# A selective state-space scan turned around: states on partitions, channels side by side in chunks of 54 tokens

### What is the reference?

```python
delta = softplus(dr @ Wdt + bdt)          # [T, D]
A = -exp(A_log)                           # [D, N]
Bs = Bs * imp; Cs = Cs * imp              # [T, N]
def step(h, inputs):
    dt, bt, ct, xt = inputs
    dA = exp(dt[:, :, None] * A)
    h = dA * h + dt[:, :, None] * bt[:, None, :] * xt[:, :, None]
    y = sum(h * ct[:, None, :], axis=-1)
    return (h, y)
ssm_out = (y + x * Dp) @ Wout
x1 = x + 0.5 * attn_out + 0.5 * ssm_out
```

### What does the change do?

States lie on the partitions and channels side by side: a step is 8 channels of one chunk of 54 tokens (the last chunk has 26), 16 steps to a chunk and 10 chunks, 160 steps. Each channel has one more slot ahead of its tokens, whose decay is 0 and whose input is the state at the end of the chunk before, copied there by GpSimd, so one scan of 440 elements runs over 8 channels. TensorE makes the arguments `delta * A` from bf16 parts (three of each factor) as a product with 72 rows; delta and u are stored to DRAM chunk by chunk and loaded back, delta into block-diagonal tiles, u as rows broadcast to all partitions. The sum over states is one f32 matmul of TensorE per token, with C in one column of a 32-column tile, 512 of them. The chunk's states are kept whole in a large tile, two in turn.

```diff
+    CHUNK, BANKS, INPUTS, ROWS_IN = 54, 3, 4, 4
+    CHANNELS = 8
+    GROUPS_D = P // CHANNELS
+    HALF_GROUPS = GROUPS_D // 2
@@ TensorE
+                def arguments(s):
+                    c, g, n, _ = at_step(s)
+                    half, at = divmod(g, HALF_GROUPS)
+                    if s >= BANKS:
+                        pe.wait_ge(scanned, s - BANKS + 1)
+                    if at == 0:
+                        pe.wait_ge(delta_loaded[half], 16 * CHANNELS * (c + 1))
+                    nc.tensor.matmul(apart(decay(s), n)[:, :, 1:], A_blocks[0:BLOCK, g, :],
+                                     delta_blocks[0:BLOCK, half, :, at * n:(at + 1) * n], start=True, stop=True).then_inc(args_made, 1)
+
+                def sum_token(c, i):
+                    j, in_tile = divmod(begins[c] + i, P)
+                    k, r = divmod(in_tile, 4)
+                    at = SPREAD - 1 + SPREAD * i - k
+                    return nc.tensor.matmul(y_bank[SPREAD * r:SPREAD * (r + 1), j * P:(j + 1) * P], C_apart[:, at:at + SPREAD],
+                                            states(c)[:, :, i + 1], start=(k == 0), stop=(k == SPREAD - 1), tile_position=(0, SPREAD * r))
...
-                def spread_out(p):
...
-                def add(p):
...
+                for s, step in enumerate(steps):
+                    if s + 2 < STEPS:
+                        arguments(s + 2)
+                    for t in step:
                         scores(t + 1)
                         attend(t)
...
+                    for i in tokens_read(s):
+                        ins = sum_token(c, i)
...
+                pe.wait_ge(scanned, STEPS)
+                for i in range(lengths[-1]):
+                    ins = sum_token(CHUNKS - 1, i)
+                ins.then_inc(y_made, 1)
+                for j in range(NT):
+                    pe.wait_ge(y_copied, j + 1)
+                    nc.tensor.transpose(bank[j][:, 0:P], y_rows[:, j * P:(j + 1) * P], m.ident[:, :]).then_inc(y_turned, 1)
@@ ScalarE
-                        nc.scalar.activation(decay[:, i, 1:T], deltaT[:, 1:T], ACT.Exp, scale=w['L2_A'][:, n:n + 1]).then_inc(decay_ready, 1)
+                def decays(s):
+                    c, g, n, _ = at_step(s)
+                    act.wait_ge(args_made, s + 1)
+                    slots = apart(decay(s), n)
+                    if g < BANKS and (c == 0 or lengths[c - 1] != n):
+                        nc.scalar.activation(slots[:, :, 0], m.ones[:, 0:CHANNELS], ACT.Copy, scale=0.0)
+                    nc.scalar.activation(slots[:, :, 1:], slots[:, :, 1:], ACT.Exp).then_inc(decay_ready, 1)
@@ GpSimd
+                def make_inputs(s):
+                    c, g, n, _ = at_step(s)
+                    if s >= INPUTS:
+                        pool.wait_ge(scanned, s - INPUTS + 1)
+                    if c:
+                        last = states(c - 1)[:, g * CHANNELS:(g + 1) * CHANNELS, lengths[c - 1]]
+                        nc.gpsimd.tensor_copy(apart(input_row(s), n)[:, :, 0], last).then_inc(carry_ready, 1)
+                    pool.wait_ge(u_loaded[s % ROWS_IN], 16 * (s // ROWS_IN + 1))
+                    nc.gpsimd.tensor_tensor(apart(input_row(s), n)[:, :, 1:],
+                                            u_row[:, s % ROWS_IN, 0:CHANNELS * n].rearrange("p (d t) -> p d t", t=n),
+                                            bc(BT[:, begins[c]:begins[c] + n].unsqueeze(1), [P, CHANNELS, n]), ALU.mult).then_inc(input_ready, 1)
@@ SyncE
+                store_u(0, u_first)
+                sp.wait_ge(delta_split, 1)
+                store_delta(0, delta_first)
+                sp.wait_ge(u_first, 16)
+                load_u(0)
+                sp.wait_ge(delta_first, 16 * PARTS)
+                for half in range(2):
+                    load_delta(0, half)
+                for s in range(1, ROWS_IN):
+                    load_u(s)
+                for c in range(1, CHUNKS):
+                    store_u(c, chunks_stored)
+                    store_delta(c, chunks_stored)
+                for s in range(ROWS_IN, STEPS):
+                    if s == GROUPS_D - 2:
+                        sp.wait_ge(chunks_stored, 16 * (1 + PARTS) * (CHUNKS - 1))
+                    sp.wait_ge(input_ready, s - ROWS_IN + 1)
+                    load_u(s)
+                    c, g = divmod(s, GROUPS_D)
+                    if g == GROUPS_D - 2 and c + 1 < CHUNKS:
+                        sp.wait_ge(args_made, c * GROUPS_D + HALF_GROUPS)
+                        load_delta(c + 1, 0)
+                    if g == HALF_GROUPS - 2 and c:
+                        sp.wait_ge(args_made, c * GROUPS_D)
+                        load_delta(c, 1)
@@ VectorE
+                def scan(s):
+                    c, g, n, size = at_step(s)
+                    dve.wait_ge(decay_ready, s + 1)
+                    dve.wait_ge(input_ready, s + 1)
+                    if c:
+                        dve.wait_ge(carry_ready, s - GROUPS_D + 1)
...
+                    nc.vector.tensor_tensor_scan(states(c)[:, g * CHANNELS:(g + 1) * CHANNELS, :].rearrange("p d s -> p (d s)"), decay(s),
+                                                 input_row(s), 0.0, ALU.mult, ALU.add).then_inc(scanned, 1)
+
+                for s, step in enumerate(steps):
+                    scan(s)
+                    for t in step:
                         highest(t)
-                    for t in step:
                         attend(t)
```

More of the change, by code:

```diff
@@ L1142, in layer2_mixer, with turned_in, tokens_read @@
     GROUPS = TILES // REP
-    OUTS, GROUP = 4, 32
-    PAIRS = N // 2
-    SUMMED, STATES, LOADS_IN, ROWS_OUT, INPUTS = 4, 4, 4, 3, 8
+    CHUNK, BANKS, INPUTS, ROWS_IN = 54, 3, 4, 4
+    CHANNELS = 8
+    GROUPS_D = P // CHANNELS
+    HALF_GROUPS = GROUPS_D // 2
+    BLOCK = CHANNELS * PARTS * PARTS
+    begins = list(range(0, T, CHUNK))
+    lengths = [min(CHUNK, T - t) for t in begins]
+    CHUNKS = len(begins)
+    STEPS = CHUNKS * GROUPS_D
     SLOTS = 2 * REP
-    FIRST = 2
+    FIRST, END = 3, STEPS - 6
     ITERATIONS = TILES + LAG + 11
[L1154 to L1166, removed]
+    steps = [[] for _ in range(STEPS)]
+    for t in range(ITERATIONS):
+        steps[FIRST + t * (END - FIRST) // ITERATIONS].append(t)
+    SPREAD = 32
+    SUM_FROM = 3
+    def turned_in(s):
+        return range(min(KV + s, QK), min(KV + s + 1, QK))
+    def tokens_read(s):
+        c, g = divmod(s, GROUPS_D)
+        if c == 0 or g < SUM_FROM:
+            return range(0)
+        n, share = lengths[c - 1], GROUPS_D - SUM_FROM
+        return range((g - SUM_FROM) * n // share, (g - SUM_FROM + 1) * n // share)
     w, cols = m.w, m.cols
@@ L1196, in layer2_mixer @@
         att_turned, attT_ready = L.counter("att_turned"), L.counter("attT_ready")
[L1197 to L1202, removed]
+        rows_gated = L.counter("rows_gated")
+        u_loaded = [L.counter(f"u_loaded{i}") for i in range(ROWS_IN)]
+        args_made, decay_ready, input_ready = L.counter("args_made"), L.counter("decay_ready"), L.counter("input_ready")
+        carry_ready, scanned = L.counter("carry_ready"), L.counter("scanned")
+        C_placed, chunk_read = L.counter("C_placed"), L.counter("chunk_read")
+        y_made, y_copied, y_turned = L.counter("y_made"), L.counter("y_copied"), L.counter("y_turned")
         yx_ready, out_made = L.counter("yx_ready"), L.counter("out_made")
@@ L1231, in layer2_mixer @@
[L1231 to L1239, removed]
@@ L1253, in by_row @@
[L1253 to L1258, removed]
+        sel_bias = sb("sel_bias", [P, 1])
+        uT, BT, CT = sb("uT", [P, T]), sb("BT", [P, T]), sb("CT", [P, T])
+        A_blocks = sb("A_blocks", [P, GROUPS_D, N], BF16)
+        delta_blocks = sb("delta_blocks", [P, 2, CHANNELS, HALF_GROUPS * CHUNK], BF16)
+        u_row = sb("u_row", [P, ROWS_IN, CHANNELS * CHUNK])
@@ new lines, in layer2_mixer @@
+        later = sb("later", [P, GROUPS_D * CHANNELS * (CHUNK + 1)])
+        spent = [m.experts[:, k, :].rearrange("p (s c) -> p s c", c=T) for k in range(2)]
+        t1, t2 = (spent[0][:, i, 0:NT * QK * HD // 2].rearrange("p (j h d) -> p j h d", j=NT, h=QK) for i in (0, 2))
+        imp, gate_g = spent[0][:, 0, :], spent[0][:, 1, :]
+        sel, softplus, drT = (spent[0][0:n, 3 + i, :] for i, n in enumerate((P, P, R)))
+        deltaT, delta_rest = spent[0][:, 6, :], spent[0][:, 7, :]
+        hidden = spent[1][:, 0:FC, :]
@@ L1261, in layer2_mixer, with states, at_step, apart @@
         att = xr
+        both_halves = m.experts[:, :, :].rearrange("p k c -> p (k c)")
+        def states(c):
+            n = GROUPS_D * CHANNELS * (lengths[c] + 1)
+            return (both_halves if c % 2 == 0 else later)[:, 0:n].rearrange("p (d s) -> p d s", s=lengths[c] + 1)
+        def at_step(s):
+            c, g = divmod(s, GROUPS_D)
+            return c, g, lengths[c], CHANNELS * (lengths[c] + 1)
+        def apart(flat, n):
+            return flat.rearrange("p (d s) -> p d s", s=n + 1)
+        def decay(s):
```

(157 more changed lines are left out.)

129 lines of the change are left out of this document (40 added, 89 removed).

### What did one profiled run look like?

How to read it: one execution, slowest core, us unless ns; L and a number is a source line. 1 busy time by engine, 2 the same in 40 slices (tenths; PEclk the granted TensorE clock), 3 DMA queues, 4 the chain that set the end, 5 groups by cost and what they waited for, 6 DMA issues and landing times. The chain is left out here.

```text
span 887.3 us, 10993 instructions; the slowest of 8 cores (878.8 to 887.3 us)
## 1 busy us (share of the span) xinstructions
PE 638.2 (72%) x3061; PEld 383.1 (43%) x3071; DVE 631.6 (71%) x1685; ACT 438.7 (49%) x1336; POOL 325.9 (37%) x351
## 2 busy tenths in 40 slices
PE   4599859948752787988898967678961097793485
PEld 1457743235721332333333323435641097793174
DVE  4821256454357999999998893587857999997644
ACT  3253237812235544555556532266645888885022
POOL 1000000002102999999998670100014971044100
PEclk8889968957965799999999998798985555555655
DMA  8510060000005999999897640000000000000100
GB/s 266 157 27 1 1 190 1 1 0 1 1 0 160 220 209 190 209 198 193 198 182 175 165 67 0 1 0 1 2 1 1 1 1 2 1 1 0 48 1 13
DMA packets 27078, 64.01 MB, mean 72 GB/s; under 512 B 3708, under 2 KB 6664, under 8 KB 26888
## 3 DMA queue, kind: packets, MB, share of 16 engines
q1 hardware_dynamic: 27016, 63.30, 30.8%
HBM read 62.11 MB, written 0.79 MB: 71 GB/s over the span
## 5 line engine op out<-in xcount | busy, mean ns | idle before, releaser
L1542 POOL TENSOR_TENSOR L_W<-l2a_in_row,l2a_uT 128x512 f32<-128x512 f32 x128 | 160.6, 1282 | 38.5 <-DVEq L1718 38.3
L1760 DVE TENSOR_TENSOR_SCAN L_W<-psum,L_W 128x1024 f32<-128x1024 f32 (+1 forms) x82 | 147.1, 1813 | 14.0 <-ACT psum L1484 10.5
L2364 DVE TENSOR_TENSOR_SCAN psum<-psum,l3a_ring 128x42 f32<-128x42 f32 (+1 forms) x768 | 131.8, 236 | 1.0 <-POOL l3a_ring L2303 0.8
L1382 PE MATMUL psum<-l2a_products,ident 128*128 128x512 f32 x256 | 126.0, 616 | 0.3
L2292 ACT ACTIVATE l3a_ring<-psum 128x21 f32<-128x21 f32 (+1 forms) x768 | 117.8, 191 | 16.7 <-DVE psum L2364 3.2
L1484 ACT ACTIVATE psum<-l2a_deltaT,side_by_side 128x511 f32<-128x511 f32 x128 | 83.7, 683 | 64.0 <-DVE L_W L1760 63.9
L2270 PE MATMUL psum<-l3a_ring,L_W 128*128 128x64 f32 x384 | 82.6, 407 | 44.2 <-ACT l3a_ring L2292 44.2
L2270 PEld LDWEIGHTS psum<-l3a_ring,L_W 128*128 128x128 f32 x384 | 82.1, 333 | 45.2 <-issue 34.0
L1567 POOL TENSOR_TENSOR l2a_products<-L_W,l2a_out_row 128x512 f32<-128x512 f32 x51 | 64.8, 1271 | 23.3 <-DVE L_W L1760 22.0
L1045 POOL CAST l1b_ones<-ones 128x128 bf16<-128x128 f32 x1 | 0.3, 291 | 185.3 <-SPq L954 185.3
L1382 PEld LDWEIGHTS psum<-l2a_products,ident 128*128 128x128 f32 x256 | 48.1, 195 | 45.4 <-issue 39.4
(11 more groups left out here) (565 smaller groups left out, 1189.4 us busy)
## 6 DMA issues: line engine op xcount, KB each, us to landing
l2a_in_row<-l2a_row_store SPq DMA_DIRECT2D x64, 512.0 KB, 5.6
l2a_out_row<-l2a_row_store SPq DMA_DIRECT2D x51, 256.0 KB, 5.6
side_by_side<-in_side_by_side_dram SPq DMA_DIRECT2D x1, 2321.0 KB
L_W<-in_L_ffn_W_dram SPq DMA_DIRECT2D x1, 2048.0 KB
L_W<-in_L_ffn_wi_dram SPq DMA_DIRECT2D x1, 2048.0 KB, 11.5
l0a_wmod<-in_L_wmod_dram SPq DMA_DIRECT2D x4, 384.0 KB, 8.4
l3b_mask<-_ffn_attention_mask_dram SPq DMA_DIRECT2D x1, 1024.0 KB, 6.7
turned<-in_turned_dram SPq DMA_DIRECT2D x1, 512.0 KB, 7.1
```

Of the source, the lines that this page charges most:

```text
L1382: ins = nc.tensor.matmul(total[:, :], m.ident[:, :], products[:, p % SUMMED, i, :], start=(p == 0 and i == 0), stop=(p == PAIRS - 1 and i ...
L1542: nc.gpsimd.tensor_tensor(inputs[:, n % INPUTS, :], in_row[:, p % LOADS_IN, n % 2, :], uT[:, :], ALU.mult)\
L1760: nc.vector.tensor_tensor_scan(state[p % STATES][:, rows, :].rearrange(both), decay[:, rows, :].rearrange(both), inputs[:, at + rows.start ...
L2364: nc.vector.tensor_tensor_scan(pre[c][:, own, :].rearrange(flat), decay[:, own, :].rearrange(flat), ring[:, t % RING, own, :].rearrange(fl ...
```

### How fast was the old version?

| | us |
|---|---|
| median time | 889.04 |
| profiled execution: its time | 889.07 |
| its span (slowest core) | 887.3 |
| busy PE / DVE / ACT / POOL | 638.2 / 631.6 / 438.7 / 325.9 |
| first scan begins | 284.66 |
| `uT` with the summed states begins | 537.77 |
| 284.66 to 440: DVE / PE / POOL / ACT busy of 155.34 | 146.41 / 131.03 / 148.55 / 81.72 |
| 440 to 522: DVE / PE / POOL / ACT busy of 82.00 | 75.23 / 71.23 / 69.85 / 43.81 |

### Did it help?

The kernel now needs 8.3% more time.

The changed kernel takes 962.09 us (median of 4 runs, 956.29 to 963.38) against 887.71 us: the ratio is 1.083, with a 95% interval of 1.077 to 1.089. It is slower by about 74 us; 884 us, between 862 and 910, had been forecast. Some executions of any of these kernels run with one die at a lower granted clock and take some per cent longer: the medians are over all executions, the ratios leave those out.

What follows compares the result with a forecast made beforehand. VectorE was taken to bound the kernel from first scan to sum, GpSimd almost as full. Terms -35 + 8 + 18 + 6 = -3 us gave about 886 us; 884 us was predicted, range 862 to 910.

Steps and rivals of the forecast that it cites:

- VectorE would save 35 us: VectorE, first scan to sum: 50.5 us of read-outs go, scans take about 162 us against 147.1; 35 us saved.
- GpSimd at 1.3 us a step, 200 us in all, just below VectorE's 210: GpSimd in the scan stretch: 1.08 us a step plus a carry copy of some 0.2 us, nearly as full as VectorE.
- 18 us for the start, from 36 stores at 0.5 us: SyncE's queue at the start: 36 stores ahead of the fifth row load leave scans without input; 18 us added.
- Nothing for the eight delta loads of each half chunk, since four row buffers would cover them: SyncE's queue after the start: the lead of four row buffers should mostly cover these loads; charged nothing.
- The strongest way to the other side: Each of 18 later delta-load groups delays row loads 1.5 us, GpSimd cannot catch up: about 913 us; no separate chance given.
- 8 us for short steps whose waits no longer hide each other: VectorE and GpSimd in the scan stretch: short steps, only three in hand, neither hides the other's waits; 8 us added.
- 6 us at the end: End of the stretch: 26 token sums, four copies and four transposes add 6 us.
- Nothing for the time ahead of the first scan: Before the first scan, at 284.66 us in the kernel before: the forecast's sum has no term for it.

### Why was the prediction wrong?

The main cause: GpSimd's rows of u came late, because SyncE issues them from one queue with many small transfers ahead of them, and only four row buffers bridge the gap. With the 36 stores of chunks 1 to 9 left out and one delta load where eight had been, and nothing else changed but the data that the loads read, the kernel took 902.4 us instead of 962.1: 59.7 of the 74 us. By the ratios to the kernel before, 1.083 and 1.014, it is 61.5 us.

- **VectorE would save 35 us.** Right. Its busy time from first scan to summed states fell from 234.2 to 198.9 us, and a scan of 440 elements took 1.067 us for a forecast 1.06. What was wrong was to let this saving reach the end: the stretch still grew from 253.1 to 323.9 us.
- **GpSimd at 1.3 us a step, 200 us in all, just below VectorE's 210.** Close for GpSimd: 1.02 us for a product and 0.20 us for a carry, 177 us in the stretch. The 210 us has no row behind it: what was left to VectorE by the forecast's own saving is 199 us. GpSimd's busy time was not the matter; it stood idle for DMA 154.9 us.
- **18 us for the start, from 36 stores at 0.5 us.** The mechanism was right and the size too small. The stores held the queue for 23.1 us, 0.64 us each; the scans stood still for 27.3 us, because the next row also landed 13.2 us after its issue, where the median later is 3.9. Another 6.6 us went for the second row, behind the 16 first delta loads, which the forecast listed and gave no price. In the first 40.4 us VectorE was idle for 35.5. Without the stores the kernel was 21.5 us faster.
- **Nothing for the eight delta loads of each half chunk, since four row buffers would cover them.** This is the step that failed. The load was priced as something that the lead hides, without comparing the two. Eight loads hold the queue for 5.77 us and the next row lands 3.9 us after issue, 9.7 us together; in two stops read from the trace 9.6 and 9.7 us pass from the product that frees the last buffer before the loads to the one that waits for the row behind them. GpSimd has four rows for this time, and its steps follow each other in 1.12 us: 4.5 us. Five microseconds are missing, 18 times, and on the slowest core GpSimd's row waits after 335 us came to 90.2 us. With one load for eight these waits fell from 75 to 90 us by the core to 5 to 33 us, and the kernel took 935.4 us (26.7 us less); on top of the missing stores the same edit was worth 38.1 us (940.6 to 902.4). Six row buffers for four, with every transfer left in, brought 926.1 us, and the row waits fell to 22 to 42 us.
- **The strongest way to the other side**, delta loads that hold the rows up by 1.5 us each, 27 us in all and 913 us for the kernel, named this mechanism. GpSimd's waits were three times as long, 5 us a stop, but not all of them reach the end: in the kernel's time the delta loads were worth 26.7 us alone and 38.1 us with the stores gone. So the price of 27 us was fair or somewhat low, and it was left out of the sum. Even with it the sum stops 49 us short, on the start and on the next term.
- **8 us for short steps whose waits no longer hide each other.** Too small. With the queue's share gone, VectorE still idled 61.8 of 257.4 us, against 19.0 of 253.1 before: 43 us, which eat the 35 us saved and more. Of the 61.8 us, 24.7 were waits for decays, 18.7 waits at the chunk borders for TensorE's sums, 12.4 waits for GpSimd's rows, and 4.6 the wait for the last sums. The forecast counted the sums that TensorE drops and nothing for what it gains: in the changed kernel the token sums kept it busy for 89.8 us and the arguments of the decays for 67.1 us. TensorE was busy for 217 of those 257 us, at a granted clock of 0.84 where it had 0.96 before. Giving the tile back two steps earlier only moved the wait to the decays (48.8 us for 28.8, with 4 us before the first scan in each) and left the time the same (ratio 1.012 after 1.014). With only about 40 of the 512 token sums the ratio was 1.001, but the granted clock fell with them, from 0.88 to 0.64. How much of this residue is TensorE's load, how much its lower clock and how much the hops between engines isn't settled.
- **6 us at the end.** Too large. From the end of the last scan to the op that takes the summed states 5.3 us pass, where 3.8 us passed before: 1.5 us more.
- **Nothing for the time ahead of the first scan.** It started 4.7 us later on the slowest core, 3.0 us by the medians of the cores. TensorE's first arguments waited until 286.8 us for the first eight of 16 delta loads, which together took 11.6 us to issue.
- **The number itself.** The terms add up to 886 us; 884 was stated, and nothing says where the 2 us went. They change nothing against 962.

The Trainium skill, "DMA: Bandwidth & Descriptors", Rules for kernel authors, says of many small transfers to coalesce them, as under 64 KB one pays mostly overhead; this case agrees, with 7.6 KB loads at 0.72 us each in the queue, where a row of 216 KB took 0.42. The same page, Issuing engines are not separate DMA queues, calls the sequencer's time to start a DMA usually small relative to the DMA itself. For a single row that holds here, 0.42 us to start and 3.9 to land. But the starts of one queue add up: eight took 5.77 us, longer than the next row needed to land.

### What carries over to other kernels?

When a queue issues both a steady stream that a consumer drains and bursts of small transfers, compare two numbers from rows: the burst's time to issue plus one landing, against the number of buffers times the consumer's step (here 9.7 us against four times 1.12). Shorter steps make the same buffers worth less lead, even where bandwidth falls: here the DMA engines' busy share went from 0.84 to 0.48, and the kernel waited for DMA all the same. And a saving on the busiest engine counts only if its feeders keep ahead: look at their lead, not at their busy time alone. A wait of a feeder is not yet time of the kernel: with seven of eight delta loads left out, 45 to 80 us of GpSimd's waits went, core by core, and 27 to 38 us of time.

### What did the runs show of the hardware that was not expected?

- A load of 7.6 KB with 9 rows took SyncE longer to issue (0.72 us in a series) than a row of 216 KB spread to 128 partitions (median 0.42 us).
- The fifth row load, issued right behind the 36 stores, landed after 13.2 us; the median of the later ones is 3.9 us, and with the stores left out no row took longer than 8.9 us on the slowest core.
- Two cuts of 21.5 and 26.7 us together gave 59.7 us. Some 4 us of the surplus come from the difference between the chips, and the rest, some 8 us, is hardly more than the 7 us over which the changed kernel's own executions spread.
- Taking work from TensorE lowered its granted clock: on the same core, with 429 instead of 1031 matmuls from 340 to 500 us, the clock was 0.64 instead of 0.89, and its busy time fell only from 142.7 to 130.3 us. The Trainium skill, "TensorE: Matmul & The Clock Gate", What's actually happening, puts it that the throttled state is the default and activity releases it; the two traces agree.
